# Unnormalised attention weights: sums by TensorE with a 0/1 mask, one division per batch

### What does this kernel compute?

```
# for both: q, k, v are split into heads; S = 512 queries, S2 = 77 keys
energy = einsum("nqhd,nkhd->nhqk", q, k) * scale      # layer 1 only: masked with -1e20
p      = softmax(energy, axis=3)                       # exp(e - max) / sum over the 77 keys
o      = einsum("nhqk,nkhd->nqhd", p, v)               # then the output projection (and bias)
```

### Which lines change?

The weights are no longer divided before they are turned. TensorE multiplies the turned weights with the 0/1 mask alone (a copy of it in f32, made by GpSimd, `own_ones`), in column groups of 32, which gives each feature's row of the output the sum of its head; these sums run five units after the scores of their unit, into a spare part of the score banks. VectorE takes their reciprocals (128x128) and multiplies them into the output of a whole batch, in the place of ScalarE's copy of it. ScalarE, TensorE and VectorE are otherwise in the same order. The score products contract over the rows of their four heads only: 64 rows in layer 0, 32 in layer 1. The bias of the values is taken through the output projection once, with a product of one column. GpSimd keeps the norms and the padding.

```diff
-            row_sum = [take(HU) for _ in range(RING)]
-            row_inv = [take(HU) for _ in range(RING)]
+            recips = [take(T) for _ in range(J)]
+            own_ones = take(CHUNKS * P).rearrange("p (c f) -> p c f", f=P)
...
+            def sums_of(layer, slot):
+
+                n, units = slot - SUM_LAG, att_units[layer]
+                if n < 0 or (layer == "l1" and units[n][2] == 0):
+                    return []
+                return [n] if layer == "l0" else [n - 2, n]
...
+            def spread_sums(slot):
+
+                return psum[:, 2 * (slot % 2), 4 * S2:4 * S2 + P]
...
             def att_pe(pe, layer, Q, second_batch, meanwhile={}):
+                def slot(n):
+                    if n >= 2:
+                        pe.wait_ge(att_centred, att_slot_count(layer, n - 2))
+                    for m in sums_of(layer, n):
+                        last = sums(n, m)
+                    if n < len(units):
+                        last = scores(n)
+                    elif not sums_of(layer, n):
+                        return
+                    last.then_inc(att_scores, 1)
+
+                def sums(n, m):
+
+                    half = units[m][2]
+                    pe.wait_ge(att_moved, base + m + 1)
+                    parts_of = [(g, group_parts(layer, g)) for g in range(P // GROUP)]
+                    parts_of = [(g, chunks) for g, (of, chunks) in parts_of if layer == "l0" or of == half]
+                    w, at = weights_t[(base + m) // 2 % 4], slice(m % 2 * P, (m % 2 + 1) * P)
+                    for i in range(max(len(chunks) for _, chunks in parts_of)):
+                        for g, chunks in parts_of:
+                            if i < len(chunks):
+                                rows_ = slice(g * GROUP, (g + 1) * GROUP)
+                                last = nc.tensor.matmul(spread_sums(n)[rows_, :], own_ones[:, chunks[i], rows_],
+                                                        w[:, chunks[i], at], start=(i == 0), stop=(i == len(chunks) - 1))
+                    return last
...
-                        last = nc.tensor.matmul(dst, Q[j][:, t * P:(t + 1) * P], k_heads[j][:, h * S2:(h + 4) * S2],
+                    for q in range(2):
+                        h, dim = half * HU + 4 * q, HEAD_DIM[layer]
+                        own = slice(h * dim, (h + 4) * dim)
+                        last = nc.tensor.matmul(dst[q], Q[j][own, t * P:(t + 1) * P], k_heads[j][own, h * S2:(h + 4) * S2],
                                                 start=(layer == "l0"), stop=True)
...
                 def turn(n):
                     u = base + n
-                    pe.wait_ge(att_normed, u + 1)
+                    pe.wait_ge(att_exps, u + 1)
...
                 for n in range(len(units)):
-                    if n + RING < len(units):
-                        scores(n + RING)
+                    slot(n + RING)
                     turn(n)
...
+                slot(len(units) + RING)
                 outputs_of(len(units) // ub - 1)
...
             def att_dve(dve, ch, layer, second_batch, meanwhile={}):
+                def slot(n):
+                    live = n < len(units)
+                    if not live and not sums_of(layer, n):
+                        return
+                    dve.wait_ge(att_scores, att_slot_count(layer, n))
+                    for m in sums_of(layer, n)[-1:]:
+                        j, t, _ = units[m]
+                        last = nc.vector.reciprocal(recips[j][:, t * P:(t + 1) * P], spread_sums(n))
...
+                        ch.link(nc.vector.tensor_reduce(m.rearrange("p (b h) -> p b h", b=2), s, AX.X, ALU.max))
+                        last = nc.vector.tensor_tensor(by_bank(w), s, m.rearrange("p (b h) -> p b h", b=2).unsqueeze(3)
+                                                       .to_broadcast([P, 2, 4, S2]), ALU.subtract)
+                    last.then_inc(att_centred, 1)
...
-                    dve.wait_ge(att_exps, u + 1)
-                    ch.link(nc.vector.tensor_reduce(row_sum[u % RING], by_head(weights[u % RING][:, 0:FLAT]), AX.X, ALU.add))
-                    nc.vector.reciprocal(row_inv[u % RING], row_sum[u % RING]).then_inc(att_inv, 1)
...
+            def heads_dve(dve, layer, j):
+
+                dve.wait_ge(att_pv, att_base[layer] + len(att_units[layer]) // J * (j + 1))
+                dve.wait_ge(att_centred, att_slot_count(layer, len(att_units[layer]) // J * (j + 1) + SUM_LAG - 1))
+                return nc.vector.tensor_tensor(FC[j][:, :], psum[:, 6 + j, :], recips[j], ALU.mult)
...
-                    nc.gpsimd.tensor_tensor(w, w, row_inv[u % RING].unsqueeze(2).to_broadcast([P, HU, S2]), ALU.mult)\
-                        .then_inc(att_normed, 1)
...
-                att_pe(pe, "l1", FA, second_batch, {10: lambda: l1_out_pe(pe, OWN), 12: own_norm_in,
+                att_pe(pe, "l1", FA, second_batch, {11: lambda: l1_out_pe(pe, OWN), 13: own_norm_in,
                                                     15: lambda: pe_norm_out(pe, "l1_moe", OWN)})
...
-                        {11: lambda: l1_add_dve(dve, OWN), 13: lambda: dve_norm_stats(dve, ch, "l1_moe", OWN),
-                         14: lambda: dve_norm_scale(dve, "l1_moe", OWN)} if LAST else {})
+                        {13: lambda: heads_dve(dve, "l1", 0).then_inc(l1_dve, 1)} | (
+                            {15: lambda: l1_add_dve(dve, OWN),
+                         17: lambda: dve_norm_stats(dve, ch, "l1_moe", OWN),
+                         19: lambda: dve_norm_scale(dve, "l1_moe", OWN)} if LAST else {}))
+                heads_dve(dve, "l1", 1).then_inc(l1_dve, 1)
```

More of the change, by code:

```diff
@@ L407, in stages_of @@
             att_exps = rsem("att_exps")
-            att_inv = rsem("att_inv")
-            att_normed = rsem("att_normed")
             att_turned = rsem("att_turned")
@@ L426, in stages_of @@
             RING = 4
+            SUM_LAG = 5
             weights = [take(CHUNKS * P) for _ in range(RING)]
@@ L464, in group_parts, with score_banks, att_slot_count @@
                 return half, range(g * wide // P, ((g + 1) * wide - 1) // P + 1)
-            def score_banks(u):
-                return psum[:, 2 * (u % 2):2 * (u % 2) + 2, 0:4 * S2].rearrange("p b (h s) -> p b h s", s=S2)
+            def score_banks(slot):
+                return psum[:, 2 * (slot % 2):2 * (slot % 2) + 2, 0:4 * S2].rearrange("p b (h s) -> p b h s", s=S2)
+            def sums_of(layer, slot):
[3 more added lines that the diff above has]
+                return [n] if layer == "l0" else [n - 2, n]
+            def att_slot_count(layer, n):
+                size = len(att_units[layer])
+                before = 0 if layer == "l0" else att_slot_count("l0", len(att_units["l0"]) + SUM_LAG - 1)
+                return before + min(n + 1, size) + sum(1 for k in range(size, n + 1) if sums_of(layer, k))
+            def spread_sums(slot):
+                return psum[:, 2 * (slot % 2), 4 * S2:4 * S2 + P]
             def by_bank(w):
@@ L483, in scores @@
                 def scores(n):
                     j, t, half = units[n]
-                    u = base + n
                     if layer == "l0" and n == len(units) // J:
                         pe.wait_ge(l0_act, l0_a("q", 1))
[L488 to L494, removed]
+                    dst = [psum[:, 2 * (n % 2) + q, 0:4 * S2] for q in range(2)]
@@ L495, in scores @@
+                    if layer == "l1":
+                        for q in range(2):
+                            nc.tensor.matmul(dst[q], picks_sb[:, 0:P].bitcast(BF16),
                                              blocked[j][:, t * S2:(t + 1) * S2].unsqueeze(1).to_broadcast([P, 4, S2]),
                                              start=True, stop=False)
-                        last = nc.tensor.matmul(dst, Q[j][:, t * P:(t + 1) * P], k_heads[j][:, h * S2:(h + 4) * S2],
+                    for q in range(2):
+                        h, dim = half * HU + 4 * q, HEAD_DIM[layer]
+                        own = slice(h * dim, (h + 4) * dim)
+                        last = nc.tensor.matmul(dst[q], Q[j][own, t * P:(t + 1) * P], k_heads[j][own, h * S2:(h + 4) * S2],
@@ L498, in scores @@
                                                 start=(layer == "l0"), stop=True)
-                    last.then_inc(att_scores, 1)
+                    return last
                 def turn(n):
                     u = base + n
-                    pe.wait_ge(att_normed, u + 1)
+                    pe.wait_ge(att_exps, u + 1)
                     if n >= 1:
@@ L526, in att_pe @@
                 for n in range(RING):
-                    scores(n)
+                    slot(n)
                 second_batch()
@@ L537, in att_pe @@
                         meanwhile[n]()
+                slot(len(units) + RING)
                 outputs_of(len(units) // ub - 1)
+                pe.wait_ge(att_centred, att_slot_count(layer, len(units) + SUM_LAG - 1))
```

(78 more changed lines are left out.)

### What did one profiled run look like?

One profiled execution on the slowest core, in us unless ns is written; L12 is line 12 of the kernel. 1 busy time (PEld: TensorE's weight loads), 2 busy tenths in 40 slices (PEclk: granted clock), 3 DMA queues, 4 the chain that ended last, 5 costly groups with the idle time before them and its releaser, 6 DMA issues.

```text
span 765.9 us, 7234 instructions; the slowest of 8 cores (756.6 to 765.9 us)
## 1 busy us (share of the span) xinstructions
PE 652.2 (85%) x2551; PEld 316.1 (41%) x2565; DVE 416.0 (54%) x1068; ACT 249.5 (33%) x405; POOL 164.1 (21%) x169
## 2 busy tenths in 40 slices
PE   5869969996879869969996968998999978999765
PEld 3444423354545444523354534443442243343433
DVE  3863782468946863682468960533522464443642
ACT  1243142213531353152213532433546521221412
POOL 1141231012432141231012440000038810000010
PEclk9999998999979999999999986999879999999988
DMA  8993000000002000000000000000000000000000
GB/s 198 283 276 76 0 1 0 1 1 1 0 1 49 1 0 1 1 0 0 0 1 1 1 0 1 0 0 1 0 1 0 2 1 0 0 1 0 0 1 7
DMA packets 18644, 17.41 MB, mean 23 GB/s; under 512 B 8563, under 2 KB 15376, under 8 KB 18480
## 3 DMA queue, kind: packets, MB, share of 16 engines
q1 hardware_dynamic: 18608, 16.95, 8.4%
HBM read 16.82 MB, written 0.13 MB: 22 GB/s over the span
## 4 chain that ended last, share of the span: by engine, by line
PE 61%; DVE 22%; issue 6%; POOL 5%; ACT 4%; DMA 1%; SPq 1%; POOLq 0%; DVEq 0%; ACTq 0%
PE psum L1205 4%; PE psum L934 4%; PE psum L1220 4%; PE psum L905 4%; PE psum L321 3%; PE psum L340 3%; DVE arena L577 3%; PE psum L521 3%; PE psum L906 3%; PE psum L1848 3%; PE psum L1849 3%; PE psum L1856 3%; DVE arena L589 3%; PE psum L507 3%; DVE arena L578 2%
## 5 line engine op out<-in xcount | busy, mean ns | idle before, releaser
L378 POOL TENSOR_TENSOR rstd<-var,minus_half 128x4 f32<-128x4 f32 (+1 forms) x41 | 37.3, 909 | 383.5 <-DVE var L358 363.3
L603 POOL TENSOR_TENSOR arena<-arena 128x616 f32<-128x616 f32 x48 | 58.1, 1215 | 96.5 <-DVE arena L592 96.5
L507 PE MATMUL psum<-consts_sb,arena 128*128 128x128 f32 x240 | 37.9, 291 | 28.9 <-POOL arena L603 25.4
L321 PE MATMUL psum<-picks_sb 128*128 128x512 bf16 x211 | 57.3, 421 | 1.0 <-issue 0.4
L547 ACT ACTIVATE arena<-arena 128x616 f32<-128x616 f32 x48 | 34.4, 717 | 64.1 <-DVE arena L578 64.1
L364 DVE TENSOR_SCALAR XN<-psum,mv,rstd 128x128 f32<-128x128 f32 x138 | 46.7, 402 | 4.5 <-POOL rstd L378 4.2
L1726 POOL TENSOR_TENSOR arena<-arena 128x512 f32<-128x512 f32 (+1 forms) x32 | 39.6, 1273 | 34.3 <-ACT arena L1633 34.3
L507 PEld LDWEIGHTS psum<-consts_sb,arena 128*128 128x128 f32 x240 | 27.4, 146 | 46.4 <-POOL arena L603 42.6
L347 DVE BATCH_NORM_STATS2 stats<-psum 128x6 f32<-128x128 f32 x138 | 31.2, 285 | 21.7 <-PE psum L328 21.3
L577 DVE TENSOR_REDUCE arena<-psum 128x8 f32<-128x616 f32 x48 | 37.0, 772 | 10.4 <-PE psum L497 7.3
L497 PE MATMUL psum<-arena,FA 128*128 128x308 f32 x128 | 42.6, 421 | 0.0
(11 more groups left out here) (367 smaller groups left out, 1152.3 us busy)
## 6 DMA issues: line engine op xcount, KB each, us to landing
l2w_sb<-in_w_dram SPq DMA_DIRECT2D x2, 1408.0 KB
blocks_sb<-in_blocks_dram SPq DMA_DIRECT2D x1, 2048.0 KB
l1w_sb<-in_W_dram SPq DMA_DIRECT2D x1, 2048.0 KB
we_sb<-in_We_dram SPq DMA_DIRECT2D x3, 512.0 KB, 8.2
XT<-in_x_dram SPq DMA_DIRECT2D x4, 256.0 KB, 4.1
l2w_sb<-in_w_dram SPq DMA_DIRECT2D x2, 512.0 KB
blocks_sb<-in_blocks_dram SPq DMA_DIRECT2D x1, 960.0 KB, 8.0
FC<-in_attn_mask_dram SPq DMA_DIRECT2D x4, 154.0 KB, 4.0
```

The costliest lines, as they stand in the source:

```text
L321: nc.tensor.matmul(dst, picks_sb[:, 0:P].bitcast(BF16), picks_sb[:, 0:T].bitcast(BF16), start=True, stop=True)
L507: last = nc.tensor.transpose(turned_chunks()[:, c * P:(c + 1) * P], weights[u % RING][:, c * P:(c + 1) * P], ident)
L603: nc.gpsimd.tensor_tensor(w, w, row_inv[u % RING].unsqueeze(2).to_broadcast([P, HU, S2]), ALU.mult)\
```

### What were the times without the change?

| | |
|---|---|
| time, median of 3 | 769.28 us |
| profiled execution, its own time | 767.71 us |
| its span on the slowest core | 765.9 us (756.6 to 765.9 over the cores) |
| TensorE busy | 652.2 us, 85% |
| VectorE busy | 416.0 us, 54% |
| ScalarE busy | 249.5 us, 33% |
| GpSimd busy | 164.1 us, 21% |
| chain that ended last | PE 61%, DVE 22%, issue 6%, POOL 5%, ACT 4% |

### What happened to the run time?

The edit cost 1.5% of the run time.

| | before | changed |
|---|---|---|
| median of four executions | 778.57 us (769.27 to 788.26) | 800.96 us (799.55 to 838.23) |
| undisturbed executions | 769.27 and 769.28 us, of these four | 779.73 and 781.58 us, two further ones |
| ratio of these | | 1.0148, 95% interval 1.0096 to 1.02 |
| TensorE busy, core 6 | 652.2 us | 686.7 us |
| VectorE busy, core 6 | 416.0 us | 409.7 us |

The change makes the kernel 1.5% slower, about 11 us. Of the changed kernel this is core 6 of the profiled execution; core 6 was also the slowest core before.

The account below looks back on a forecast made before the run. TensorE was to become the limit in place of VectorE; first attentions +1.5 us each (+3), second ones -1 us in the first round and -3 us in the second, gave 768 us, no change, range 756 to 785.

Parts of the forecast that it names:

- a pure saving of 0.5 us a unit: Two score products, about 1.3 us a unit one after the other: in separate row groups, if overlapping, about 0.5 us goes.
- The feared case: Row groups do not overlap: 16 units lose 0.5 us each in both second attentions, first ones 1.5 us each; about 787 us.
- VectorE paced the attentions before: Both attentions before: VectorE takes about 2.45 us per unit of 128 queries by 8 heads; TensorE idles 0.36 us each turn.
- The reciprocal of 128x128: VectorE, from PSUM: estimated 0.9 us, every unit of the first attention and every second unit of the second.
- The sums: TensorE's sums of the weights, with 128 columns: estimated 0.65 us a unit in the first attention.
- they wait for ScalarE's copy: TensorE's sums wait for ScalarE's copy of the turned weights, which the next scores used to cover; no separate size given.
- The sum: All attentions: first +1.5 us each time (+3), second -1 us in the first round, -3 us in the second; 768 us.
- the forecast of no change: Whole kernel: 768 us, 756 to 785; within 2% had chance 0.72, faster by over 2% 0.10, slower 0.18.
- A unit of the second attention: Second attention, if the score products overlap: about 2.75 us a unit, near the present 2.65 averaged with the outputs.
- The sums of a pair: TensorE's sums in the second attention: 1.4 us for each pair, as only two of four column groups alternate.

### Why was the prediction wrong?

**The main cause.** The kernel became 1.5% slower because TensorE's granted clock falls to its lower level, 1.2 GHz, for 13 to 21 us at the start of each of the four attentions (mean clock 0.76 to 0.83 in them on an undisturbed core, where it was 1.00, 0.93, 1.00 and 0.91), and it falls with the score products over a head's own rows. When only the score products were put back to 128 rows, which adds work, the undisturbed cores took 765.5 us on average; with the change they took 775.8, and 762.2 before it. When only the score products (and with them the order of the mask products) were changed in the kernel before, they took 775.3 us. When 54 unread products over all 128 rows were added in the openings of each round, the clock stayed at 1.00 on the core that was read, its four attentions took 29.9, 54.1, 29.6 and 55.8 us, where they take 35.4, 59.0, 34.3 and 60.7 with the change, and the average was 760.2 us.

**How the products bring the clock down** is shown in part. In the first attention VectorE paces the opening, the two score products of a unit take 0.79 us where they took 1.30, and the time saved becomes idle time of TensorE before the clock falls. In the second attention no idle time is added before the fall: the gap ahead is 1.80 us with and without the change, TensorE then works without a gap, and the clock is down within 1.1 to 1.7 us on all eight cores. With the score products over 128 rows, the same gap and the same order, it holds. So there it is the 32-row products themselves, at no loss of busy time; for the 64-row products of the first attention, idle time and rows were not separated. The Trainium skill, page "TensorE: Matmul & The Clock Gate", section "What's actually happening", calls the throttled state the default, which activity releases. If busy time is taken for activity, the first attention agrees in direction (3.08 of 4 us busy and the clock at 1.00, against 2.03 of 4 us and 0.52 in the next 4 us); the second does not, as the clock stood at 0.50 through 18 us in which TensorE was shown busy for 16.9.

**The step that failed.** The prediction added up TensorE's work with durations of the kernel before, all taken at full clock (turn 0.76 us, scores 1.3 us), and counted the narrower score products as a pure saving of 0.5 us a unit. It looked for the danger in the opposite place: its way to a slower kernel was that the two row groups would not overlap. They do overlap, and it is with these products that the clock falls. At half clock the turn takes 1.33 us and a unit of the first attention 4.56 us, against 2.94 us at full clock. That the undisturbed executions, 779.73 and 781.58 us, still lie between the 756 and 785 us forecast is luck: nothing the range was made from is what happened. The feared case itself was mis-sized too: with the score products over 128 rows, not overlapping, the second attentions took 55.9 and 57.8 us, 1.8 and 2.0 us more than with the added products, where the prediction counted 8 us for each.

**What it had right.** VectorE paced the attentions before, and TensorE does after: VectorE waits 26.3 us in place of 10.4 ahead of the maximum. The reciprocal of 128x128 was estimated at 0.9 us from one twice as wide and takes 0.957. The sums were estimated at 0.65 us a unit in the first attention and take 0.65 at full clock. That they wait for ScalarE's copy is so, 0.89 us a time. The sum was +1.5 us for each first attention, -1 and -3 us for the second ones; with the clock held by the added products it came out at about +1 and +0.7 us for the first attentions, 0 and -4 for the second ones (29.9 and 29.6 against 28.9, 54.1 against 54, 55.8 against 59.7; 1.29 us of added products ahead of each second attention are left out). So the forecast of no change holds for the change with its clock held (760.2 us on average, against 762.2 before), and not for the change as it was made.

**A size that was off.** A unit of the second attention was forecast at 2.75 us. With the clock held, four units took 12.43 us, 3.1 us a unit. The greater part of the difference is the scores: with their mask products they take 1.10 us a unit, where 1.3 less the saving of 0.5 had been counted, so the saving was 0.2 us. The sums of a pair take 1.71 us, where 1.4 had been forecast, and of two pairs one waits 0.49 us for ScalarE. The attention as a whole is no longer for it; its last units, which have no more scores to make, go faster.

**Something given back.** With the change the stage behind the last attention starts at full clock: its first eight expert products take 3.68 us, where they took 6.16 us before. That is 2.5 of the 4.3 us that the kernel regains behind the attentions.

**Left open.** Why the own-row products bring the clock down, and why it comes back when it does, is not settled; nor is it whether it is the fewer rows or the running side by side. In the second attention it stayed at half for 20.5 us with TensorE shown busy for 19.4 of them. Short falls are no mark of the change: before it, the clock fell in a first attention on three of the eight cores, for at most 6.8 us in all, and with the change for 6.8 to 17.1 us on every core. The runs show that added 128-row products in the opening avoid the long fall, not how much would do. Whether another order of sums and scores, which hides ScalarE's copy, would make the change faster than the kernel before was not tried.

### What carries over to other kernels?

Before making TensorE's products shorter or narrower, look at its granted clock in that stretch, and look again after the change: here 0.2 to 0.5 us saved on a unit cost between 1.0 and 6.4 us in each attention, and that not only where TensorE had become idle. Take no duration of TensorE for granted across a change. Where narrow products open a stretch, putting them back to all rows was worth 10.3 us here, and adding full-row products nobody reads 15.6 us. A slow clock is paid only where TensorE sets the pace: with VectorE in front, the first attention stood at 0.82 without loss; at 0.73 it lost 3 us.

### What did the hardware show that was not expected?

- Score products in separate row groups, 64 rows or 32 rows each, into different banks run side by side: a pair takes 0.79 us in either form, a pair over 128 rows 1.20 to 1.30 us, at full clock. The Trainium skill, page "TensorEngine Tiling (Array Packing)", section "Key Properties", says that tiles can load and multiply in parallel; this trace agrees.
- In the second attention the clock fell 1.1 to 1.7 us after its first product, on all eight cores, with 32-row score products and TensorE busy from the first product on; with 128-row ones behind the same gap of 1.80 us it held there.
- In the second round's first attention the clock fell after idle gaps of TensorE of 1.22, 0.75 and 2.39 us; in the kernel before, gaps of 0.69, 0.24 and 1.77 us at the same places left it at 1.00.
- Once down, it stayed at 0.50 through a stretch of 18 us in which TensorE was shown busy for 16.9.
